# Attention and FFN layer on eight cores: norms of the queries through the query bank, six x buffers, rotation ahead of statistics

## The chip, the cores and the metric

The kernel runs on all eight NeuronCores of one Trainium2 chip. Each core works alone on its part: there is no exchange between cores. The metric is the device time of the slowest core in microseconds (us), before: a median of 1582.65 us over three runs.

## The reference, cut to what matters

```python
x = L0_attn_x                                   # [4, 2048, 2048] f32
x = x + attention(layernorm(x), w_aq, w_ak, w_av, w_ao)
x = x + ffn(layernorm(x), wq_gate, s_gate, wq_up, s_up, wq_down, s_down)

def attention(x, ...):                          # 4 key/value groups x 4 heads, head size 128
    q = rope(einsum('bim,ghmd->bghid', x, w_aq)); k = rope(einsum('bim,gmd->bgid', x, w_ak))
    v = einsum('bim,gmd->bgid', x, w_av)
    s = einsum('bghid,bgjd->bghij', q, k) / sqrt(128)    # causal mask, softmax over j
    return einsum('bghid,ghdm->bim', einsum('bghij,bgjd->bghid', softmax(s), v), w_ao)
```

The FFN is `down(silu(gate(x)) * up(x))` with integer weights less 128, times a scale for each row; its code isn't touched by the change.

## The kernel before, in words

Two cores share one sequence of 2048 rows. Each core computes keys and values of all 2048 rows and queries, attention, projection and FFN of its own 1024. PSUM has eight banks of 512 f32 columns. Each engine runs its own hand-written order of work, and semaphores tie them together.

**Stage A** (to about 199 us) works on 16 x tiles of 128 rows. SyncE loads tile t into one of four buffers `xst` (L207) and waits, from tile 4 on, until ScalarE has normalised tile t - 4. VectorE takes the statistics (`norm_x`, four `bn_stats` at L667 and two small operations), ScalarE turns them into a scale (L557, L560, L562) and writes the bf16 tile (`apply_x`, L570), TensorE transposes it (L310) and ScalarE copies it out (L577, `evict_xt`). The keys are 16 rounds (c, g): 16 matmuls (L330), ScalarE's square (L588), VectorE's rotation (`rope_k`: L693, L695, L698, L703), the norms (L318: a matmul with ones on the squares, into bank 6) and VectorE's maximum of them (L708, `max_k`). TensorE's key round i waits for the rotation of round i - 2, and the norms of round i - 1 wait for the maximum of round i - 2. The values (L345) follow one chunk of 512 rows later. On VectorE `rope_k(c, g)` begins with the statistics of x tile 4c + g + 6, and ends with the maximum of the round before. GpSimd issues the casting loads of weights: `wk` when x tile 1 and 3 have landed, `wv` (L264) when x tile 5 has.

**Attention** is a loop over 16 heads of 12 units. In unit U TensorE writes the scores of unit U (L399, two matmuls into a pair of banks 0 to 3), then weighs the values of unit U - 2 (L421) and sums the probabilities (L428), then runs a block of the next head's query projection into bank 7 (L362; four blocks for each half of 512 rows, units 0 to 3 and 4 to 7). ScalarE does the exponentials (L627) and copies the queries out of bank 7 (L601, units 4 and 8). VectorE multiplies masks (L783) and rotates the queries in pieces between them: of the second half, L693 in unit 8, L695 and L698 in unit 9, L703 in unit 10. GpSimd squares the queries (L273).

The exponential needs a bound of the scores: norms of the next head's queries (L378, two matmuls with ones), their maximum (L753, `max_q`), a product (L759), logarithm and exponential on ScalarE (L607, L609, `bound_q`), and a last product (L764, `bias_q`). Before, both norms are computed in unit 10 into a pair of the score banks, so the pairs swap their order at every head. These lines say it:

```python
elif u == 0:
    e.wait_ge(qmax_done, h + 1)                 # L392
elif u == 1 or (u == 11 and h + 1 < HEADS):
    e.wait_ge(exp_done, U)                      # L394
```

All other units wait for `exp_done` U - 1 alone. A projection, a second layer norm and the FFN (L495, L526) follow.

Of the kernel before, what the change touches and what calls it, by code (L numbers as in the profile page):

```python
# [37 lines left out]
def stage_a(T, K, V, Q, N):  # L38


    for t in range(4):
        T(t)
    for c in range(4):
        for g in range(G):
            K(c, g)
            if c < 3:
                T(4 * (c + 1) + g)
            if c:
                V(4 * (c - 1) + g)
    V(12)  # L50
    Q(0)
    V(13)
    Q(1)
    V(14)
    N(0)
    V(15)


ORDER = [(0, 0), (0, 3), (0, 1), (0, 2),
# [11 lines left out]
    return h, u, half, kp, max(0, 128 * (kp - 4 * half))  # L71


def score_banks(U):


    h, u = U // NH, U % NH
    return 2 * ((13 * h + u + (u == 11 and h + 1 < HEADS)) % 2)


def norm_banks(h):

    return 2 * ((13 * (h - 1) + 11) % 2) if h else 2


def build():
# [42 lines left out]

    wk = [at(f"a_wk{g}", 4 * g, [128, MCN * 128], BF16) for g in range(G)]  # L130
    wv = [at(f"a_wv{i}", 16 + 4 * i, [128, 4 * 512], BF16) for i in range(4)]
    xst = [at(f"a_xst{i}", (32, 40, 144, 152)[i], [128, M], F32) for i in range(4)]
    xln = [at(f"a_xln{i}", 190 + 4 * i, [128, M], BF16) for i in range(3)]
    xlT = [at(f"a_xlT{c}", 48 + 16 * c, [128, MCN * 512], BF16) for c in range(4)]
    KT = at("a_KT", 112, [128, G * T], BF16)
# [34 lines left out]
    def bankb(b):  # L170
# [1 line left out]

    const_in, tab_in, tab2_in, sc_in, eps_done = sems(
        nc, "const_in", "tab_in", "tab2_in", "sc_in", "eps_done")
    x_in = sems(nc, "x_in0", "x_in1", "x_in2", "x_in3")
    wk_in = sems(nc, *(f"wk_in{g}" for g in range(G)))
    wv_in = sems(nc, *(f"wv_in{i}" for i in range(4)))
    wq_in = sems(nc, *(f"wq_in{i}" for i in range(3)))
# [23 lines left out]

    def sync(y):
        def x_load(t):
            if t >= 4:
                y.wait_ge(xln_done, t - 3)
            y.dma_start(xst[t % 4].ap(), dx[t * 128:(t + 1) * 128, :]).then_inc(x_in[t % 4], 16)  # L207

        x_load(0)
        y.dma_start(ident.ap(), dident).then_inc(const_in, 16)  # L210
        y.dma_start(ones.ap(), dones).then_inc(const_in, 16)
        y.dma_start(mask.ap(), dmask).then_inc(const_in, 16)
        x_load(1)
        x_load(2)
        x_load(3)
        y.dma_start(cosT[0].ap(), dcos[:, 0:1024]).then_inc(tab_in, 16)
        y.dma_start(sinT[0].ap(), dsin[:, 0:1024]).then_inc(tab_in, 16)
        for t in range(4, NT):
            x_load(t)
            if t == 7:  # L220
                y.dma_start(cosT[1].ap(), dcos[:, 1024:2048]).then_inc(tab2_in, 16)
                y.dma_start(sinT[1].ap(), dsin[:, 1024:2048]).then_inc(tab2_in, 16)
                y.dma_start(sgt.ap(), dsg).then_inc(sc_in, 16)
                y.dma_start(sut.ap(), dsu).then_inc(sc_in, 16)
        y.wait_ge(pvz_mm, NU)
# [12 lines left out]
        y.wait_ge(t2_mm, 2 * OWN)
        y.dma_start(sdb.ap(), bass.AP(dsd.tensor, 0, [[0, 128], [1, M]])).then_inc(sd_in, 16)
        y.wait_ge(x2n_done, OWN)  # L240
        y.wait_ge(r_out[0], 16 * OWN // 2)
        y.wait_ge(r_out[1], 16 * OWN // 2)
        for t in range(OWN):
            y.dma_start(rsl[t].ap(), drbuf[t * 128:(t + 1) * 128, 0:512]).then_inc(rs_in[t], 16)
        for n in range(4 * OWN):
            mc4, t = n // OWN, n % OWN
            y.wait_ge(out_done, n + 1)
            y.dma_start(dout[t * 128:(t + 1) * 128, mc4 * 512:(mc4 + 1) * 512],
                        ost[t].ap()).then_inc(o_out[t], 16)
            if mc4 < 3:  # L250
                y.dma_start(rsl[t].ap(), drbuf[t * 128:(t + 1) * 128, (mc4 + 1) * 512:
                                               (mc4 + 2) * 512]).then_inc(rs_in[t], 16)
        for t in range(OWN):
            y.wait_ge(o_out[t], 16 * 4)

    def gpsimd(q):
# [12 lines left out]
        for h in range(HEADS):  # L269
            for n in (2 * h, 2 * h + 1):  # L270
                q.wait_ge(qcp_done, n + 1)
                q.wait_ge(n2q_mm, h)
                q.tensor_tensor(sqq[n % 2].ap(), qraw[n % 2].ap(), qraw[n % 2].ap(),  # L273
                                ALU.mult).then_inc(sqq_done, 1)
            q.wait_ge(q_mm, 2 * h + 2)
# [26 lines left out]
    def tensor(e):  # L302
# [50 lines left out]
        def queries(n, first, last):  # L353

            h, c = n // 2, n % 2
            if first == 0:
                if c == 0:
                    e.wait_ge(wq_in[h % 3], 16 * (h // 3 + 1))
                if n:
                    e.wait_ge(qcp_done, n)  # L360
            for mc in range(first, last):
                mm = e.matmul(bank(7), wq[h % 3].ap()[:, mc * 128:(mc + 1) * 128],  # L362
                              xlT[c].ap()[:, mc * 512:(mc + 1) * 512],
                              start=(mc == 0), stop=(mc == MCN - 1))
            if last == MCN:
                mm.then_inc(q_mm, 1)

        def norms_q(h):

            e.wait_ge(sqq_done, 2 * h + 2)  # L370
            if h:
                e.wait_ge(exp_done, NH * (h - 1) + 10)
            else:
                e.wait_ge(kr_step, 64)
                e.wait_ge(sqk_done, 16)
            b = norm_banks(h)
            for half in range(2):
                mm = e.matmul(bank(b + half), ones.ap(), sqq[half].ap(), start=True, stop=True)  # L378
            mm.then_inc(n2q_mm, 1)

        def scores(U):
            h, u, half, kp, c0 = unit(U)
# [3 lines left out]
            if U == 0:  # L386
                e.wait_ge(kr_step, 64)
                e.wait_ge(t_ev, 2 * NT)
            elif U == 1:
                e.wait_ge(qmax_done, 1)  # L390
            elif u == 0:
                e.wait_ge(qmax_done, h + 1)  # L392
            elif u == 1 or (u == 11 and h + 1 < HEADS):
                e.wait_ge(exp_done, U)  # L394
            else:
                e.wait_ge(exp_done, U - 1)
            b = score_banks(U)
            for j in range(2):
                mm = e.matmul(bank(b + j)[:, c0:512],  # L399
                              KT.ap()[:, g * T + j * 1024 + kp * 128:  # L400
                                      g * T + j * 1024 + (kp + 1) * 128],
                              qT[h % 2].ap()[:, half * 512 + c0:half * 512 + 512],
# [33 lines left out]
        for U in range(NU + 2):  # L436
# [5 lines left out]
            if h + 1 < HEADS:  # L442
                if u < len(QBLOCKS):
                    half, first, last = QBLOCKS[u]
                    queries(2 * h + 2 + half, first, last)
                if u == 10:
                    norms_q(h + 1)

        def project(k, p):

# [17 lines left out]
        def transpose_x2(k):  # L468
            e.wait_ge(x2n_done, k + 1)
            if k == 0:  # L470
                e.wait_ge(lnz_done, NQ)
                e.wait_ge(qcp_done, NQ)
            for i in range(2):
                if k:
                    e.wait_ge(t2_ev, 2 * k - 1 + i)
# [73 lines left out]
    def scalar(s):  # L549
# [15 lines left out]
        def apply_x(t):  # L565
            scale_and_offset(t, bn_step, rs_step)
            if t >= 3:
                s.wait_ge(t_mm, 2 * (t - 2))
            r = rst.ap()[:, (t % 3) * 4:(t % 3) * 4 + 4]
            s.activation(xln[t % 3].ap(), xst[t % 4].ap(), AF.Identity, bias=r[:, 2:3],  # L570
                         scale=r[:, 1:2]).then_inc(xln_done, 1)

        def evict_xt(t):
            c, j = t // 4, t % 4
            for i in range(2):
# [1 line left out]
                s.copy(bass.AP(xlT[c], 8 * i * 512 + j * 128,  # L577
                               [[MCN * 512, 128], [512, 8], [1, 128]]),
                       bankb(i)).then_inc(t_ev, 1)
            if t + 2 < NT:  # L580
                apply_x(t + 2)

        def square_k(c, g):
            i = 4 * c + g
# [31 lines left out]
        for U in range(NU + 2):  # L616
# [3 lines left out]
            if U < NU:  # L620
# [3 lines left out]
                if U >= 4:  # L624
                    s.wait_ge(pvz_mm, U - 3)
                n = 2 * (h % 2) + half
                s.activation(PT[U % 4].ap().rearrange("p (j q) -> p j q", j=2)[:, :, c0:512],  # L627
                             bank(score_banks(U), 2).rearrange("p (j q) -> p j q", j=2)[:, :, c0:512],
                             AF.Exp, bias=nbq.ap()[:, n:n + 1]).then_inc(exp_done, 1)
            if U >= 2 and (U - 2) % NH in (3, 11):  # L630
                hf = 2 * ((U - 2) // NH) + ((U - 2) % NH == 11)
# [31 lines left out]
    def vector(v):  # L663
# [14 lines left out]
                            ALU.mult).then_inc(bn, 1)  # L678

        def norm_x(t):  # L680
            v.wait_ge(x_in[t % 4], 16 * (t // 4 + 1))
            if t >= 3:
                v.wait_ge(xln_done, t - 2)
            for i in range(4):
                stats(xst[t % 4].ap(), t, i, bn_step)
            aggregate(t, bn_step)

        def rope_part(k, src, c, col, step, n):
# [24 lines left out]
                norm_x(t + 2)  # L713

        def rope_k(c, g):
            if c < 3 and 4 * c + g + 6 < NT:
                norm_x(4 * c + g + 6)
            i = 4 * c + g
            if i == 0:
                v.wait_ge(tab_in, 32)  # L720
# [5 lines left out]
            rope_add(KT.ap()[:, g * T + c * 512:g * T + (c + 1) * 512], kr_step, i)  # L726
            if i:
                max_k(i - 1)

        def after_v(t):  # L730
            if t == 12:
# [15 lines left out]
            else:  # L747
                rope_add(qT[(n // 2) % 2].ap()[:, (n % 2) * 512:(n % 2 + 1) * 512], qr_step, n)

        def max_q(h):  # L750
            v.wait_ge(n2q_mm, h + 1)
            qm = qmx.ap()[:, (h % 2) * 8:(h % 2) * 8 + 8]
            v.tensor_reduce(qm[:, 0:2], bank(norm_banks(h), 2).rearrange("p (j q) -> p j q", j=2),  # L753
                            AX.X, ALU.max).then_inc(qmax_done, 1)
            if h == 0:
                v.wait_ge(k2_step, 2)
            v.wait_ge(qmax_done, h + 1)
            g = h // 4
            v.tensor_scalar(qm[:, 2:4], qm[:, 0:2], k2s.ap()[:, 4 + g:5 + g], 1e-18,  # L759
                            ALU.mult, ALU.max).then_inc(qpr_done, 1)  # L760
# [30 lines left out]

        for U in range(NU + 2):
            h, u = U // NH, U % NH
            if h + 1 < HEADS and u == 11:
                max_q(h + 1)
            if U < NU:
                mask_diagonal(U)
            if U >= 2 and (U - 2) % NH in (3, 11):
# [172 lines left out]
```

## Time and profile before

| what | value |
|---|---|
| median of three runs | 1582.65 us (1582.0 to 1583.83) |
| the profiled execution, its own time | 1574.39 us |
| its longest span (core 3) | 1572.3 us |
| spans of the eight cores | 1568.3 to 1572.3 us |
| granted TensorE clock, mean over the span | 0.993 to 0.995 |
| TensorE busy | 1484.2 us, 94% |
| VectorE, ScalarE, GpSimd busy | 514.3, 416.5, 141.2 us |

The span runs from the first to the last instruction of a core, and 2.1 us of the execution lie outside the longest one. A granted clock of 1.0 is 2.4 GHz and one of 0.5 is 1.2 GHz. The profile is one execution; its rows below are of core 3, the slowest, where they don't name another.

### The profile page before, as it was taken

How to read it: one execution, taken by the hardware profiler on the slowest of the kernel's cores; microseconds unless marked ns; L12 is line 12 of the kernel's file. 1: busy time of each engine (PE TensorE's matmuls, PEld its weight loads, DVE VectorE, ACT ScalarE, POOL GpSimd, SP SyncE). 2: the span in 40 equal slices, each digit the busy share in tenths (PEclk: the TensorE clock that was granted, in tenths of full speed). 3: DMA queues.
4: the chain of work that ended last, by engine and by line, in shares of the span. 5: the costliest groups of instructions: out<-in, count | busy, mean ns of one | idle time of the engine just before them, and what ended most of it. 6: DMA issues, size and time to landing. Idle time of an engine off the chain costs nothing.

```text
span 1572.3 us, 19500 instructions; the slowest of 8 cores (1568.3 to 1572.3 us)
## 1 busy us (share of the span) xinstructions
PE 1484.2 (94%) x7344; PEld 693.4 (44%) x7344; DVE 514.3 (33%) x835; ACT 416.5 (26%) x542; POOL 141.2 (9%) x208
## 2 busy tenths in 40 slices
PE   1599999999999899999999999999999999999998
PEld 1245444444444444444444444444444444444443
DVE  3585445555555344311111111111111112221312
ACT  5565166666676433300000000000000000000000
POOL 0000021212211100000000000000001000100000
PEclk9889999999999999999999999999999999999999
DMA  9932023323210964264454444444445235757672
GB/s 245 240 109 41 4 51 55 54 55 54 40 29 1 172 203 153 98 138 70 79 81 71 77 80 74 74 81 77 71 81 88 46 54 101 154 116 147 129 131 67
DMA packets 40121, 145.08 MB, mean 92 GB/s; under 512 B 4960, under 2 KB 5088, under 8 KB 35808
## 3 DMA queue, kind: packets, MB, share of 16 engines
q0 software_dynamic: 24768, 90.19, 34.6%
q1 hardware_dynamic: 15264, 53.66, 10.8%
q8 instruction: 61, 1.00, 0.3%
q14 instruction: 28, 0.23, 0.1%
HBM read 217.23 MB, written 16.78 MB: 149 GB/s over the span
## 4 chain that ended last, share of the span: by engine, by line
PE 84%; DVE 5%; ACT 5%; DMA 4%; issue 2%; ACTq 0%; DVEq 0%; SPq 0%
PE ps L495 39%; PE ps L526 19%; PE ps L362 6%; PE ps L463 6%; DMA a_xst<-x_kv 4%; PE ps L345 4%; ACT a_PT L627 3%; PE ps L330 3%; PE ps L399 2%; PE ps L421 2%; PE ps L428 2%; DVE s_qmx L753 1%; DMA c_xo<-x_kv 1%; DVE a_t L698 1%; DVE a_t L695 1%
## 5 line engine op out<-in xcount | busy, mean ns | idle before, releaser
L495 PE MATMUL ps<-c_x2T,d_wt 128*128 128x512 bf16 x2816 | 608.1, 379 | 1.7 <-ACT c_x2T L651 1.7
L495 PEld LDWEIGHTS ps<-c_x2T,d_wt 128*128 128x128 bf16 x2816 | 275.5, 98 | 333.9 <-issue 1.9
L526 PE MATMUL ps<-e_wd,d_gu 128*128 128x512 bf16 x1408 | 304.1, 379 | 1.6 <-DVE d_gu L851 1.6
L851 DVE SCALAR_TENSOR_TENSOR d_gu<-ps,s_sut,d_gsil 128x1024 bf16<-128x1024 f32 x44 | 56.5, 1284 | 502.7 <-PE ps L495 502.7
L526 PEld LDWEIGHTS ps<-e_wd,d_gu 128*128 128x128 bf16 x1408 | 137.7, 98 | 168.0 <-issue 2.1
L660 ACT ACTIVATE d_gsil<-ps,s_sgt 128x1024 f32<-128x1024 f32 x44 | 49.1, 1117 | 545.1 <-PE ps L495 545.1
L627 ACT ACTIVATE a_PT<-ps,s_nbq 128x1024 bf16<-128x1024 f32 x192 | 172.3, 903 | 63.1 <-PE ps L399 53.3
L362 PE MATMUL ps<-a_xlT,a_wq 128*128 128x512 bf16 x512 | 130.3, 379 | 0.0
L399 PE MATMUL ps<-a_qT,a_KT 128*128 128x512 bf16 (+3 forms) x384 | 93.5, 325 | 27.4 <-DVE s_qmx L753 20.8
L463 PE MATMUL ps<-a_wo,a_oT 128*128 128x512 bf16 x512 | 111.8, 379 | 0.0
L291 POOL DMA_DIRECT2D d_wt<-w_gu x88 | 47.0, 537 | 646.9 <-PE ps L495 619.7
L844 DVE TENSOR_SCALAR e_wd<-e_wd 128x2048 bf16<-128x2048 bf16 x44 | 30.3, 695 | 199.9 <-DMA e_wd<-w_d 199.9
L421 PE MATMUL ps<-a_PT,a_VT 128*128 128x512 bf16 (+3 forms) x384 | 93.6, 325 | 0.3 <-DVE a_PT L783 0.3
L428 PE MATMUL ps<-a_PT,s_ones 128*128 128x512 bf16 (+3 forms) x384 | 93.7, 326 | 0.1
L273 POOL TENSOR_TENSOR a_sqq<-a_qraw 128x512 bf16<-128x512 f32 x32 | 48.7, 1522 | 308.6 <-ACT a_qraw L601 308.6
L463 PEld LDWEIGHTS ps<-a_wo,a_oT 128*128 128x128 bf16 x512 | 49.8, 98 | 58.8
L330 PE MATMUL ps<-a_xlT,a_wk 128*128 128x512 bf16 x256 | 64.0, 407 | 11.7 <-ACT a_xlT L577 10.1
L362 PEld LDWEIGHTS ps<-a_xlT,a_wq 128*128 128x128 bf16 x512 | 47.8, 98 | 49.5 <-issue 3.1
L399 PEld LDWEIGHTS ps<-a_qT,a_KT 128*128 128x128 bf16 x384 | 33.2, 97 | 80.1 <-issue 48.2
L783 DVE TENSOR_TENSOR a_PT<-a_PT,s_mask 128x256 bf16<-128x256 bf16 x128 | 37.3, 292 | 91.3 <-ACT a_PT L627 90.5
L345 PE MATMUL ps<-a_wv,a_xlT 128*128 128x512 bf16 x256 | 57.7, 379 | 0.0
L821 DVE TENSOR_SCALAR d_wt<-d_wt 128x2048 bf16<-128x2048 bf16 x88 | 56.7, 686 | 0.0
(63 smaller groups left out, 789.4 us busy)
## 6 DMA issues: line engine op xcount, KB each, us to landing
d_wt<-w_gu POOLq DMA_DIRECT2D x88, 512.0 KB, 5.2
e_wd<-w_d POOLq DMA_DIRECT2D x44, 512.0 KB, 5.6
a_xst<-x_kv SPq DMA_DIRECT2D x16, 1024.0 KB, 17.8
a_wq<-w_q POOLq DMA_DIRECT2D x16, 512.0 KB, 6.2
a_wo<-w_o POOLq DMA_DIRECT2D x16, 512.0 KB, 8.7
c_xo<-x_kv SPq DMA_DIRECT2D x8, 1024.0 KB, 7.8
r_buf<-c_rt SPq DMA_DIRECT2D x8, 1024.0 KB, 4.7
e_rsl<-r_buf SPq DMA_DIRECT2D x32, 256.0 KB, 8.0
```

The costliest lines, as they stand in the source:

```text
L330: mm = e.matmul(bank(2 + i % 2), wk[g].ap()[:, mc * 128:(mc + 1) * 128], xlT[c].ap()[:, mc * 512:(mc + 1) * 512], start=(mc == 0), stop=(m ...
L345: mm = e.matmul(bank(4 + t % 2), xlT[c].ap()[:, mc * 512 + j * 128:mc * 512 + (j + 1) * 128], wv[mc // 4].ap()[:, (mc % 4) * 512:(mc % 4 + ...
L362: mm = e.matmul(bank(7), wq[h % 3].ap()[:, mc * 128:(mc + 1) * 128], xlT[c].ap()[:, mc * 512:(mc + 1) * 512], start=(mc == 0), stop=(mc == ...
L399: mm = e.matmul(bank(b + j)[:, c0:512], KT.ap()[:, g * T + j * 1024 + kp * 128: g * T + j * 1024 + (kp + 1) * 128], qT[h % 2].ap()[:, half ...
L421: e.matmul(bank(4 + half)[:, c0:512], VT.ap()[:, (8 * j + kp) * 512 + g * 128:(8 * j + kp) * 512 + (g + 1) * 128], PT[U % 4].ap()[:, j * 5 ...
L428: mm = e.matmul(bank(6)[:, c0:512], ones.ap(), PT[U % 4].ap()[:, j * 512 + c0:(j + 1) * 512], start=(first and j == 0), stop=(last and j = ...
L463: mm = e.matmul(bank(n % 6), oT.ap()[:, h * 1024 + k * 128:h * 1024 + (k + 1) * 128], wo[h].ap()[:, p * 512:(p + 1) * 512], start=(h == 0) ...
L495: mm = e.matmul(bank(b0 + p), wt[(2 * hc + w) % 8].ap()[:, mc * 128:(mc + 1) * 128], x2T.ap()[:, mc * 1024 + p * 512:mc * 1024 + (p + 1) * ...
L526: return e.matmul(bank(t), guT[hc].ap()[:, t * 128:(t + 1) * 128], wd[i % 5].ap()[:, hh * 512:(hh + 1) * 512], start=(hc == 0), stop=(hc = ...
L627: s.activation(PT[U % 4].ap().rearrange("p (j q) -> p j q", j=2)[:, :, c0:512], bank(score_banks(U), 2).rearrange("p (j q) -> p j q", j=2) ...
L821: v.tensor_scalar(wt[i % 8].ap(), wt[i % 8].ap(), -128.0, None, ALU.add).then_inc(deq_done, 1)
L851: v.scalar_tensor_tensor(guT[hc].ap(), bank(6 if hc % 2 else 2, 2), sut.ap()[:, hc:hc + 1], gsil[hc % 2].ap(), ALU.mult, ALU.mult).then_in ...
```

## The change

Five edits are made. The norms of each half of the queries go into bank 7, one half after the other (`norms_q(n)` in units 9 and 10 of the attention loop), and VectorE reduces each half by itself (`max_q(n)` in units 10 and 11, ahead of that unit's mask); the scores keep a fixed alternation of their two bank pairs and no longer wait for the maxima. The x tiles have six buffers for the first six tiles; later tiles reuse four of them. ScalarE normalises x tile t + 1 instead of t + 2 after copying out tile t, from tile 4 on. The value weights wait for x tile 7, since `x_in[1]` at 32 now means that tile. On VectorE the statistics of x tile 4c + g + 6 stand behind the rotation and the maximum instead of ahead of them. Stage A ends in V(14), N(0), V(15), N(1) instead of V(14), N(0), V(15).

```diff
+def x_place(t):
+
+    if t < 6:
+        return t, 1, None
+    return (t - 6) % 4, (t - 6) // 4 + 2, t - 6 if t < 10 else t - 4
...
-            if t >= 4:
-                y.wait_ge(xln_done, t - 3)
+            i, _, held = x_place(t)
+            if held is not None:
+                y.wait_ge(xln_done, held + 1)
...
-                q.wait_ge(n2q_mm, h)
+                if h:
+                    q.wait_ge(n2q_mm, n - 1)
...
-                if n:
+                if c:
                     e.wait_ge(qcp_done, n)
+                elif n:
+                    e.wait_ge(qmax_done, n)
...
+        def norms_q(n):
+            e.wait_ge(sqq_done, n + 1)
+            if n % 2:
+                e.wait_ge(qmax_done, n)
             else:
+                e.wait_ge(qcp_done, n + 2)
+            e.matmul(bank(7), ones.ap(), sqq[n % 2].ap(), start=True, stop=True).then_inc(n2q_mm, 1)
...
             elif U == 1:
-                e.wait_ge(qmax_done, 1)
-            elif u == 0:
-                e.wait_ge(qmax_done, h + 1)
-            elif u == 1 or (u == 11 and h + 1 < HEADS):
-                e.wait_ge(exp_done, U)
+                e.wait_ge(sqk_done, 16)
             else:
                 e.wait_ge(exp_done, U - 1)
...
-                if u == 10:
-                    norms_q(h + 1)
+                if u in (9, 10):
+                    norms_q(2 * h + 2 + (u == 10))
...
-            if t + 2 < NT:
+            if t < 3:
                 apply_x(t + 2)
+            elif 4 <= t < NT - 1:
+                apply_x(t + 1)
...
         def rope_k(c, g):
-            if c < 3 and 4 * c + g + 6 < NT:
-                norm_x(4 * c + g + 6)
...
+            if c < 3 and 4 * c + g + 6 < NT:
+                norm_x(4 * c + g + 6)
...
-            v.tensor_reduce(qm[:, 0:2], bank(norm_banks(h), 2).rearrange("p (j q) -> p j q", j=2),
-                            AX.X, ALU.max).then_inc(qmax_done, 1)
+            v.tensor_reduce(qm[:, n % 2:n % 2 + 1], bank(7), AX.X, ALU.max).then_inc(qmax_done, 1)
+            if n % 2 == 0:
+                return
...
-            if h + 1 < HEADS and u == 11:
-                max_q(h + 1)
+            if h + 1 < HEADS and u in (10, 11):
+                max_q(2 * h + 2 + (u == 11))
```

## Rows read from the trace of the kernel before

**Rows 1.** Page, costly groups: busy us, mean ns of one, idle before.

```profile
L362 PE MATMUL ps<-a_xlT,a_wq 128*128 128x512 bf16 x512 | 130.3, 379 | 0.0
```

**Rows 2.** Who waited for whom: us in total, times, longest us.

```profile
PE ps L399 <- DVE s_qmx L753: 20.8, 15, 1.5
PE ps L318 <- DVE s_kmx L708: 15.7, 2, 13.5
```

**Rows 3.** One stretch: PE, PEld, DVE, ACT, POOL busy, PEclk, DMA share, GB/s.

```profile
5.00:76.00 71.00, 28.69 (x178) 16.14 (x178) 33.11 (x65) 37.86 (x52) 4.38 (x8) 0.93 1.01 254
```

**Rows 4.** Timeline, stage A: start us, us, engine, line, operation, [idle before <-releaser].

```profile
53.68 1.91 ACT L577 COPY a_xlT<-ps 128x1024 bf16<-128x1024 bf16 x2
59.85 5.30 PE L330 MATMUL ps<-a_xlT,a_wk 128*128 128x512 bf16 x16
...
71.87 2.47 DVE L667 BATCH_NORM_STATS2 s_bn<-a_xst 128x6 f32<-128x512 f32 x4 [13.29 <-DMA a_xst<-x_kv]
...
76.20 2.10 ACT L570 ACTIVATE a_xln<-a_xst,s_rst 128x2048 bf16<-128x2048 f32 x1
...
77.84 0.68 DVE L708 TENSOR_REDUCE s_kmx<-ps 128x1 f32<-128x512 f32 x1
...
78.67 0.59 PE L318 MATMUL ps<-a_sqk,s_ones 128*128 128x512 bf16 x1 [13.52 <-DVE s_kmx L708]
...
82.49 5.93 PE L330 MATMUL ps<-a_xlT,a_wk 128*128 128x512 bf16 x16 [1.52 <-DVE a_t L693]
...
88.47 1.06 PE L310 MATMUL ps<-s_ident,a_xln 128*128 128x128 bf16 x16
```

**Rows 5.** DMA issues, x tiles 8 (at 40.06) and 12 (78.36): KB, us to landing.

```profile
a_xst<-x_kv SPq DMA_DIRECT2D x1, 1024.0 KB, 31.7
...
a_xst<-x_kv SPq DMA_DIRECT2D x1, 1024.0 KB, 4.6
```

**Rows 6.** Timeline, one change of heads (units 8 to 11, then 0 to 2).

```profile
232.94 0.59 PE L399 MATMUL ps<-a_qT,a_KT 128*128 128x512 bf16 x2
...
233.78 3.13 ACT L627 ACTIVATE a_PT<-ps,s_nbq 128x1024 bf16<-128x1024 f32 x3
...
235.88 0.29 DVE L783 TENSOR_TENSOR a_PT<-a_PT,s_mask 128x256 bf16<-128x256 bf16 x1 [1.12 <-ACT a_PT L627]
...
236.34 0.59 PE L378 MATMUL ps<-a_sqq,s_ones 128*128 128x512 bf16 x2
236.92 0.68 DVE L698 TENSOR_TENSOR a_t<-a_qraw,a_sin 64x512 f32<-64x512 f32 x1
...
237.06 0.59 PE L399 MATMUL ps<-a_qT,a_KT 128*128 128x512 bf16 x2
...
238.31 1.22 DVE L753 TENSOR_REDUCE s_qmx<-ps 128x2 f32<-128x1024 f32 x1
...
239.68 0.59 PE L399 MATMUL ps<-a_qT,a_KT 128*128 128x512 bf16 x2 [1.38 <-DVE s_qmx L753]
...
240.89 1.12 ACT L627 ACTIVATE a_PT<-ps,s_nbq 128x1024 bf16<-128x1024 f32 x1 [0.42 <-DVE s_nbq L764]
...
244.21 0.49 PE L399 MATMUL ps<-a_qT,a_KT 128*128 128x384 bf16 x2
```

**Rows 7.** Timeline, the first head's units 0 to 2.

```profile
198.78 0.59 PE L399 MATMUL ps<-a_qT,a_KT 128*128 128x512 bf16 x2
...
200.39 1.48 ACT L627 ACTIVATE a_PT<-ps,s_nbq 128x1024 bf16<-128x1024 f32 x2 [0.37 <-PE ps L399]
...
201.65 0.48 PE L399 MATMUL ps<-a_qT,a_KT 128*128 128x384 bf16 x2 [0.22 <-ACT a_PT L627]
```

**Rows 8.** Key norms of round 1: core 3, then core 4 with a window's clock.

```profile
58.73 0.38 PE L318 MATMUL ps<-a_sqk,s_ones 128*128 128x512 bf16 x1 [2.16 <-DVE s_kmx L708]
...
59.99 0.38 PE L318 MATMUL ps<-a_sqk,s_ones 128*128 128x512 bf16 x1 [1.76 <-DVE s_kmx L708]
...
60.00:64.00 4.00, 4.00 (x31) 2.33 (x32) 0.00 (x0) 2.78 (x4) 0.00 (x0) 1.00 1.00 169
```

More of the change, by code:

```diff
@@ L56, in stage_a @@
     V(15)
+    N(1)
 ORDER = [(0, 0), (0, 3), (0, 1), (0, 2),
@@ L71, in unit @@
     return h, u, half, kp, max(0, 128 * (kp - 4 * half))
[L74 to L83, printed above, removed]
+def x_place(t):
+    if t < 6:
+        return t, 1, None
+    return (t - 6) % 4, (t - 6) // 4 + 2, t - 6 if t < 10 else t - 4
 def build():
@@ L131, in build @@
     wv = [at(f"a_wv{i}", 16 + 4 * i, [128, 4 * 512], BF16) for i in range(4)]
-    xst = [at(f"a_xst{i}", (32, 40, 144, 152)[i], [128, M], F32) for i in range(4)]
+    xst = [at(f"a_xst{i}", (32, 40, 144, 152, 96, 104)[i], [128, M], F32) for i in range(6)]
     xln = [at(f"a_xln{i}", 190 + 4 * i, [128, M], BF16) for i in range(3)]
@@ L174, in build @@
         nc, "const_in", "tab_in", "tab2_in", "sc_in", "eps_done")
-    x_in = sems(nc, "x_in0", "x_in1", "x_in2", "x_in3")
+    x_in = sems(nc, *(f"x_in{i}" for i in range(6)))
     wk_in = sems(nc, *(f"wk_in{g}" for g in range(G)))
@@ L204, in x_load @@
         def x_load(t):
-            if t >= 4:
-                y.wait_ge(xln_done, t - 3)
-            y.dma_start(xst[t % 4].ap(), dx[t * 128:(t + 1) * 128, :]).then_inc(x_in[t % 4], 16)
+            i, _, held = x_place(t)
+            if held is not None:
+                y.wait_ge(xln_done, held + 1)
+            y.dma_start(xst[i].ap(), dx[t * 128:(t + 1) * 128, :]).then_inc(x_in[i], 16)
         x_load(0)
@@ L366, in queries @@
                 mm.then_inc(q_mm, 1)
[L368 to L372, printed above, removed]
-            else:
[L374 to L379, printed above, removed]
+        def norms_q(n):
+            e.wait_ge(sqq_done, n + 1)
+            if n % 2:
+                e.wait_ge(qmax_done, n)
+            else:
+                e.wait_ge(qcp_done, n + 2)
+            e.matmul(bank(7), ones.ap(), sqq[n % 2].ap(), start=True, stop=True).then_inc(n2q_mm, 1)
         def scores(U):
@@ L389, in scores @@
             elif U == 1:
-                e.wait_ge(qmax_done, 1)
-            elif u == 0:
-                e.wait_ge(qmax_done, h + 1)
-            elif u == 1 or (u == 11 and h + 1 < HEADS):
-                e.wait_ge(exp_done, U)
+                e.wait_ge(sqk_done, 16)
             else:
                 e.wait_ge(exp_done, U - 1)
-            b = score_banks(U)
             for j in range(2):
-                mm = e.matmul(bank(b + j)[:, c0:512],
+                mm = e.matmul(bank(2 * (U % 2) + j)[:, c0:512],
                               KT.ap()[:, g * T + j * 1024 + kp * 128:
@@ L471, in transpose_x2 @@
                 e.wait_ge(lnz_done, NQ)
-                e.wait_ge(qcp_done, NQ)
+                e.wait_ge(qmax_done, NQ)
             for i in range(2):
@@ L569, in apply_x @@
             r = rst.ap()[:, (t % 3) * 4:(t % 3) * 4 + 4]
-            s.activation(xln[t % 3].ap(), xst[t % 4].ap(), AF.Identity, bias=r[:, 2:3],
+            s.activation(xln[t % 3].ap(), xst[x_place(t)[0]].ap(), AF.Identity, bias=r[:, 2:3],
                          scale=r[:, 1:2]).then_inc(xln_done, 1)
@@ L627, in scalar @@
                 s.activation(PT[U % 4].ap().rearrange("p (j q) -> p j q", j=2)[:, :, c0:512],
-                             bank(score_banks(U), 2).rearrange("p (j q) -> p j q", j=2)[:, :, c0:512],
+                             bank(2 * (U % 2), 2).rearrange("p (j q) -> p j q", j=2)[:, :, c0:512],
                              AF.Exp, bias=nbq.ap()[:, n:n + 1]).then_inc(exp_done, 1)
@@ L680, in norm_x @@
         def norm_x(t):
-            v.wait_ge(x_in[t % 4], 16 * (t // 4 + 1))
+            buf, fills, _ = x_place(t)
+            v.wait_ge(x_in[buf], 16 * fills)
             if t >= 3:
@@ L684, in norm_x @@
             for i in range(4):
-                stats(xst[t % 4].ap(), t, i, bn_step)
+                stats(xst[buf].ap(), t, i, bn_step)
             aggregate(t, bn_step)
@@ L748, in part_q, with max_q @@
                 rope_add(qT[(n // 2) % 2].ap()[:, (n % 2) * 512:(n % 2 + 1) * 512], qr_step, n)
-        def max_q(h):
-            v.wait_ge(n2q_mm, h + 1)
+        def max_q(n):
+            h = n // 2
+            v.wait_ge(n2q_mm, n + 1)
             qm = qmx.ap()[:, (h % 2) * 8:(h % 2) * 8 + 8]
-            v.tensor_reduce(qm[:, 0:2], bank(norm_banks(h), 2).rearrange("p (j q) -> p j q", j=2),
-                            AX.X, ALU.max).then_inc(qmax_done, 1)
+            v.tensor_reduce(qm[:, n % 2:n % 2 + 1], bank(7), AX.X, ALU.max).then_inc(qmax_done, 1)
+            if n % 2 == 0:
+                return
             if h == 0:
                 v.wait_ge(k2_step, 2)
-            v.wait_ge(qmax_done, h + 1)
+            v.wait_ge(qmax_done, n + 1)
             g = h // 4
```

## The prediction

> **What bounds the kernel now.** I read the page first: TensorE is busy for 94% of the span, at full clock but for the first slices. Then the list of waits, because an engine this full gains by nothing but shorter waits of its own. Two concern the changed code [rows 2]: 15 waits of the scores for the maximum of the query norms, 20.8 us together, and 15.7 us of key norms waiting for a maximum of keys, nearly all of it one wait of 13.5 us. Then the timeline of stage A and of one change of heads, and the windows and single DMA issues of stage A.
>
> In stage A the 16 DMA engines are full from 5 to 76 us (share 1.01, 254 GB/s) [rows 3]. X tile 8 is issued at 40.06 and lands 31.7 us later, at 71.8; tile 12, alone, lands in 4.6 us [rows 5]. VectorE stands in the statistics of tile 8 from 58.6 to 71.87, and the rotation of key round 2 and the maximum of round 1 (77.84) are queued behind. So TensorE, through with key round 2 near 65, idles 13.52 us until 78.67 [rows 4]. Tiles 4 to 7 are in SBUF by 51.8; their work isn't what is missing.
>
> At a change of heads TensorE waits for four things. Of a period of 21.24 us, 19.0 is matmuls (0.22 us for each of 512 columns: one lasts 0.379, a pair 0.59 [rows 1, 6]). The rest is the wait for L753 (1.38 as the profile counts it, 1.55 from start to start) and two of 0.3 us before the scores of units 11 and 1, which wait for the exponential just before them. What sets L753 isn't the norms' matmuls (236.34): VectorE first needs exponential 9, then the mask (235.88), L695, L698 (236.92) and L703, and starts the maximum at 238.31 [rows 6].
>
> **Stage A, rotation first.** Key round 3, the transposes of tile 7 and key round (1, 0) need only tiles up to 7 and maxima up to round 1, which now stand ahead of tile 8 on VectorE. They run while tile 8 is in flight. Would they be done in time? ScalarE now normalises tile t + 1 after copying out t, a chain of 1.9 (copies) + 1.2 + 2.1 us per tile [rows 4]. From 48.3 that puts the transposes of 5 at 53.5, 6 at 59.3, 7 near 65.2, copied out at 68; key round (1, 0) ends at 72 to 74. That costs nothing while it is under 78.7, a cover of over 4 us.
>
> The maximum of round 2 is behind tile 8 on VectorE, at the same distance (statistics, rotation, maximum: 71.8 to 78.5). So the norms after round (1, 0) start at 78.67, where the norms after round 2 started before, and the transposes of tile 8 follow at 78.9; its normalised rows are there at 78.3 [rows 4]. Before, they came at 88.47. That is 9.6 us earlier. From it goes the clock: before, round (1, 0) started at 82.49 at the lower level, and its 16 matmuls took 5.93 us where full clock takes 3.6 [rows 4], 2.3 us lost. TensorE will have idled again before 78.67, so this loss moves to tile 8's transposes and the first values. 9.6 - 2.3 = **7.3 us gained**; bounds 9.6 (clock kept up) and 6.4 (the transposes lose 0.85 too, as those at 79.05 did). After that a round is 8.0 us of matmuls before and after, ScalarE's next tile is ready some 1.6 us ahead, and VectorE needs 6.6 us per round.
>
> **Six buffers and value weights.** Counted at 0. The six buffers issue tiles 4 to 9 earlier, but into a queue that never runs dry and keeps its order [rows 3]. Weights held back by some 2 us of DMA time swap places with bytes of x within the same full stretch; tile 8 stays within 0.5 us of 71.8. The cover is that values start at 80.8 and the last of `wv`, landed at 68.6 before, needs until 72. Bounds: nothing lost; at most tile 8 so early that round (1, 0) sets the pace, 4.7 us gained.
>
> Perfetto Trace Analysis of the Trainium skill (Optimization Strategy) says that the same gap again and again on the engine that should be full can mean too few buffers for the next tile. By that rule the buffers would bring those 4.7 us and the time would be 1566.6; rows 3 speak against it, since the DMA engines had no idle time to fill.
>
> **The change of heads.** Removed: the wait for L753 and both 0.3 us waits. Added: the norms of the second half wait for the maximum of the first, because both use bank 7. Where does that maximum stand? On VectorE behind L695 and L698 of unit 9, and these behind mask 9 and exponential 9. L698 starts at 236.92, the next operation 0.60 to 0.72 later, a maximum of 512 columns takes 0.68 (L708 [rows 4]), the signal 0.15: norms of the second half at 238.40 (bounds 238.27 to 238.47). TensorE is ready for them at 236.50: one norm inserted before scores 10, everything else as before. So it waits 1.9 us (about 1.75 as the profile counts). Behind this instruction are scores 11, and behind them ScalarE's exponential 11 and both maxima's chain.
>
> From there the matmuls up to scores 2 of the next head need 5.50 us: norm 0.22, scores 11 0.43, weights and sums of unit 9 0.65, scores 0 0.43, unit 10 0.86, four query matmuls 0.86, scores 1 0.11, unit 11 0.86, five queries 1.08. Scores 2 at 243.90, before 244.21 [rows 6]. Is anything later than this? Exponential 11 runs from 239.4 to 240.5, the bound's chain takes 0.9 more (as before, from L607 to exponential 0), exponential 0 ends at 242.5: in time by 1.2 us. So 0.31 us per head, 15 times: **4.7 us gained** (bounds 3.6 and 6.6). The 2.2 us idle of a period becomes 1.9; the wait isn't removed but moved.
>
> **The start of attention.** The second norm is now behind the last values, at 198.57, its maximum from 199.1 to 199.8. From the end of a maximum to exponential 0 are 1.36 us (239.53 to 240.89 [rows 6]): 201.1, before 200.39; scores 2 follow 1.26 later as before [rows 7]. **0.7 us lost**, once.
>
> Sum: -7.3 + 0.7 - 4.7 = -11.3 us. The profiled execution took 1574.4 us, so it would be 1563.1. The median of the runs shown is 1582.65, 8.3 us above the profiled one; I take the difference over unchanged: **1571.3 us**.
>
> **Rivals.**
> - *No wait takes the place of the old one.* If the first maximum came before 236.5, scores 2 would be at 241.98, 2.23 us per head or 33.4 us, 28.7 more than I count: 1542.6. For it: the 20.8 us are there [rows 2]. Against: the order on VectorE, with mask 9 at 235.88 and two rotations before the maximum. 4%.
> - *Slower: the clock falls at every change of heads.* In stage A of core 3 a TensorE idle of 2.16 us [rows 8] was followed by key round 2 at the lower level: 5.30 us [rows 4], 1.7 lost. On core 4 the idle was 1.76 us and the clock stayed at 1.00 [rows 8]. My new wait is one of 1.75, before it was 1.38 and 0.3 nearby with the clock at 1.00. At 1.7 us a head 15 heads cost 25: 1597. It decides from 7 heads on. 9%. TensorE: Matmul & The Clock Gate of the Trainium skill (A second HAM failure mode: psum-queue depth-cycling) describes short idles between groups of matmuls that cycle through banks as enough for the clock to fall and rise over and over; that is this case. The trace agrees for 2.16 us and not for 1.76.
> - *Stage A gains nothing*, because the longer chain on ScalarE, or weights that now collide with tile 8, delay its transposes by 7 us or more: 1578.6. The cover of 4 us speaks against. 10%.
> - *Tile 8 comes early* through the buffers or the held weights: up to 4.7 us more, 1566.6. 7%.
>
> **How the numbers follow.** My forecast has 70%, with its own range of 1567 to 1574 (the bounds of its terms add up to -15.5 and -9.3 us). A measurement of this kernel can tell about 0.2%, 3.2 us. The range 1563 to 1578 takes in the early tile 8 and most of a stage A that gains nothing; outside are the first two rivals in the main. Faster: 69 of my 70, both early cases (4 + 7), 6 of 10 of stage A's rival (it gains 4 us) and 1 of the clock's: 87%. Same: 6%. Slower: 7%.
>
> **What would show it.** Per step: (1) the 13.5 us wait of L318 for L708 shrinks to one of 4 to 7 us, after key round (1, 0) instead of round 2, and still ends near 78.7; (2) the transposes of tile 8 near 79 and those of tile 9 near 89; (3) tile 8 landing near 71.8; (4) a new group, norms of the queries waiting for their maximum, 15 times about 1.75 us, 26 us together, and none of scores waiting for a maximum; (5) a period of 20.9 us; (6) granted clock 1.00 from 90 us on. Wrong would be: norms waiting under 1 us, the clock at 0.5 inside attention, tile 8 landing before 68 or after 74, or ScalarE's copy of tile 7 after 73.

## The result, and the profile after

The changed kernel took 1571.45 us, the median of four executions (1570.21 to 1573.49); the kernel before took 1583.24 us beside it. The ratio is 0.9929, 95% interval 0.991 to 0.9949: faster by about 11.8 us. The prediction was 1571.3 us.

The profiled execution (1570.21 us) was 4.2 us shorter than that of before (1574.39), while the medians are 11.8 us apart. Cores 4 to 7 had a granted clock of 0.989 to 0.994 in all four executions, against 0.995 or more on cores 0 to 3, and in the profiled one they lost about 4 us in the down stage (308 instead of 303.7 us), which the profile of no later kernel shows. So I compare stages, core by core:

| stage, mean of the eight cores | before | after |
|---|---|---|
| start of attention (first score matmul) | 196.9 us (194.9 to 198.8) | 187.5 us (183.2 to 192.3) |
| attention, first to last score matmul | 331.8 us | 328.4 us |
| from there to the first FFN matmul | 120.9 us | 120.7 us on cores 0 to 3, 123.9 on 4 to 7 |
| down stage | 303.7 us | 303.7 us on cores 0 to 3, 307.9 on 4 to 7 |

The list of waits of the slowest core (7): us in total, times, longest us.

```profile
PE ps L376 <- DVE s_qmx L749: 27.2, 15, 1.9
...
PE ps L343 <- DMA a_wv<-w_v: 5.8, 2, 4.7
PE ps L391 <- ACT a_PT L621: 2.0, 5, 0.7
```

The two waits of [rows 2] are gone. The first line is the new one at the changes of heads: 15 times 1.81 us, the norms of the second half (L376) waiting for the maximum of the first (L749). The second was not expected: values (L343) waiting for the value weights. Stage A on core 7, TensorE's timeline (columns as in [rows 4]):

```profile
68.69 3.61 PE L328 MATMUL ps<-a_xlT,a_wk 128*128 128x512 bf16 x16 [1.93 <-DVE a_t L688]
72.14 0.38 PE L316 MATMUL ps<-a_sqk,s_ones 128*128 128x512 bf16 x1
72.36 1.06 PE L308 MATMUL ps<-s_ident,a_xln 128*128 128x128 bf16 x16
73.25 1.89 PE L343 MATMUL ps<-a_wv,a_xlT 128*128 128x512 bf16 x8
76.25 1.02 PE L343 MATMUL ps<-a_wv,a_xlT 128*128 128x512 bf16 x4 [1.11 <-DMA a_wv<-w_v]
81.94 1.87 PE L343 MATMUL ps<-a_wv,a_xlT 128*128 128x512 bf16 x4 [4.67 <-DMA a_wv<-w_v]
83.60 5.44 PE L328 MATMUL ps<-a_xlT,a_wk 128*128 128x512 bf16 x16
88.88 0.38 PE L316 MATMUL ps<-a_sqk,s_ones 128*128 128x512 bf16 x1
89.09 1.06 PE L308 MATMUL ps<-s_ident,a_xln 128*128 128x128 bf16 x16
```

The norms that follow key round (1, 0) (L316, 72.14; they are those of the round before it) don't wait, and the transposes of tile 8 come at 72.36, 14.4 us before those of the same core in the kernel before (86.72; core 3's are in [rows 4]). Then the first values stop twice for weights still in flight, and the key round behind runs at the lower clock (5.44 us for 3.6). On core 3 the transposes of tile 8 are at 69.66, the wait for the weights is 3.70 us, and tile 9's transposes come at 83.22. The cause is in the single DMA issues of core 3: x tile 8, issued at 22.36, then the last of the value weights, issued at 48.8 (KB, us to landing).

```profile
a_xst<-x_kv SPq DMA_DIRECT2D x1, 1024.0 KB, 33.1
...
a_wv<-w_v POOLq DMA_DIRECT2D x1, 512.0 KB, 28.1
```

Tile 8 lands at 55.5, before it was 71.8 [rows 5]. The last value weights land at 76.9, before 68.6. In the mean of the eight cores tile 8 lands at 57.5 (before 69.8) and the last value weights at 78.8 (before 66.8).

A change of heads on core 7, first TensorE, then VectorE (lines that answer to [rows 6]):

```profile
249.96 0.38 PE L376 MATMUL ps<-a_sqq,s_ones 128*128 128x512 bf16 x1
250.17 0.59 PE L391 MATMUL ps<-a_qT,a_KT 128*128 128x512 bf16 x2
...
253.43 0.38 PE L376 MATMUL ps<-a_sqq,s_ones 128*128 128x512 bf16 x1 [1.80 <-DVE s_qmx L749]
253.71 0.59 PE L391 MATMUL ps<-a_qT,a_KT 128*128 128x512 bf16 x2
```

```profile
251.16 0.69 DVE L690 TENSOR_TENSOR a_t<-a_qraw,a_sin 64x512 f32<-64x512 f32 x1
251.88 0.69 DVE L693 TENSOR_TENSOR a_t<-a_qraw,a_sin 64x512 f32<-64x512 f32 x1
252.59 0.69 DVE L749 TENSOR_REDUCE s_qmx<-ps 128x1 f32<-128x512 f32 x1
```

The first norm is through near 250.3, but its maximum stands behind L690 and L693 and starts at 252.59; 0.15 us after its end the second norm starts. The same norm of the head before starts at 232.42, so the period is 21.01 us.

### The profile page after: what moved, and what is told of

Read it like the earlier page. It is cut to its first block, busy times and chain, and to the rows that moved or that the text cites. A ratio compares the mean times of both kernels' runs of the same rounds, so it can differ in the third digit from the quotient of the medians.

```text
span 1568.5 us, 19559 instructions; the slowest of 8 cores (1554.5 to 1568.5 us)
## 1 busy us (share of the span) xinstructions
PE 1484.1 (95%) x7344; PEld 697.2 (44%) x7344; DVE 518.5 (33%) x851; ACT 412.4 (26%) x542; POOL 140.2 (9%) x208
## 4 chain that ended last, share of the span: by engine, by line
PE 87%; DMA 5%; ACT 3%; DVE 3%; issue 1%; SPq 0%; ACTq 0%; POOL 0%; DVEq 0%; POOLq 0%
PE ps L487 39%; PE ps L518 20%; PE ps L362 7%; PE ps L455 6%; PE ps L343 3%; PE ps L413 3%; PE ps L420 3%; PE ps L391 3%; PE ps L328 3%; DMA a_xst<-x_kv 2%; ACT a_PT L621 2%; DMA a_wv<-w_v 2%; DMA c_xo<-x_kv 1%; DVE s_qmx L749 1%; DVE a_t L693 1%
## 5 line engine op out<-in xcount | busy, mean ns | idle before, releaser
L518 PE MATMUL ps<-e_wd,d_gu 128*128 128x512 bf16 x1408 | 308.2, 383 | 1.6 <-DVE d_gu L848 1.6
L343 PE MATMUL ps<-a_wv,a_xlT 128*128 128x512 bf16 x256 | 59.6, 386 | 5.8 <-DMA a_wv<-w_v 5.8
L391 PEld LDWEIGHTS ps<-a_qT,a_KT 128*128 128x128 bf16 x384 | 36.9, 97 | 41.9 <-issue 4.2
```

Source lines behind the costliest of these rows:

```text
L343: mm = e.matmul(bank(4 + t % 2), xlT[c].ap()[:, mc * 512 + j * 128:mc * 512 + (j + 1) * 128], wv[mc // 4].ap()[:, (mc % 4) * 512:(mc % 4 + ...
L391: mm = e.matmul(bank(2 * (U % 2) + j)[:, c0:512], KT.ap()[:, g * T + j * 1024 + kp * 128: g * T + j * 1024 + (kp + 1) * 128], qT[h % 2].ap ...
L518: return e.matmul(bank(t), guT[hc].ap()[:, t * 128:(t + 1) * 128], wd[i % 5].ap()[:, hh * 512:(hh + 1) * 512], start=(hc == 0), stop=(hc = ...
```

## The experiments

Twelve kernels were run. Start of attention and length of attention (first to last score matmul) are means of the eight cores of one profiled execution, in us; ratios are against the kernel before, run beside each (its medians: 1573.1 to 1574.7 us).

| kernel | start | attention | median | ratio [95%] |
|---|---|---|---|---|
| norms_only | 195.9 | 328.4 | 1571.62 | 0.9994 [0.9983, 1.0004] |
| stage_only | 187.4 | 331.6 | 1565.63 | 0.9956 [0.994, 0.9972] |
| rot_apply | 187.9 | 331.6 | 1566.07 | 0.9954 [0.9932, 0.9977] |
| rot_alone | 212.9 | 331.6 | 1591.65 | 1.0115 [1.0086, 1.0145] |
| apply_alone | 196.8 | 331.6 | 1574.62 | 1.0001 [0.9991, 1.0011] |
| scales_late | 194.9 | 331.6 | 1572.87 | 0.9994 [0.9983, 1.0005] |
| wv_at5 | 188.4 | 328.4 | 1565.61 | 0.9941 [0.9919, 0.9964] |
| four_buf | 187.1 | 328.4 | 1564.85 | 0.9941 [0.9918, 0.9963] |
| max_late | 189.4 | 355.4 | 1592.33 | 1.0115 [1.0099, 1.0131] |
| max_early | 187.3 | 299.3 | 1535.25 | 0.9762 [0.974, 0.9784] |
| best_wv7 | 187.2 | 299.3 | 1534.09 | 0.9745 [0.9729, 0.976] |
| best_wv6 | 181.9 | 299.3 | 1530.9 | 0.9726 [0.9709, 0.9744] |

### Which part gives what

**norms_only**: the new norms and maxima; buffers, both orders and the start of `wv` as before.

> Only the edits of the norms (bank 7, one half after the other, fixed score banks, V(15) before N(1)); x buffers, value weights, ScalarE's order and VectorE's order in stage A as before. Theory 1 (the wait moves: the second norm stands 1.8 us behind the first maximum, 15 times): first to last score matmul 328.4 us where before has 331.7, start of attention unchanged within 0.5 us, time 3 to 4 us less, ratio 0.9975 to 0.9985. Rival (the 20.8 us of waits are won): 20 us or more less, ratio under 0.988.

**stage_only**: the kernel before with the four edits of stage A, norms as before.

> Only the four edits of stage A; norms of the queries as before. Theory 1: the first score matmul comes 9 to 10 us earlier in the mean over the cores (187.5 where before has 196.9, as in the changed kernel), attention as long as before (331.7 us), time 9 us less, ratio 0.994. Rival (much of stage A's gain comes with the new norms): under 6 us less.

The edits of stage A give the whole gain at the start (9.5 us; 9.4 in the whole change), those of the norms the whole gain in attention (3.4 us in both). That norms_only starts 1.0 us earlier has no reason in its edits: tile 8 landed 0.8 us earlier in the mean of the cores, with the same loads in the same order. So a difference of 1 us at the start can't be told. The time of norms_only fell by only 1 us: of the 4.3 us that the mean core had gained when attention ended, 1.3 went before the first FFN matmul (122.1 us from there, before 120.9), and the slowest core sets the time. Its ratio of 0.9994, with no change inside the interval, falls short of the 0.9975 to 0.9985 that I expected.

### Stage A: the orders

**rot_apply**: the kernel before with both orders, but four buffers and `wv` after tile 5.

```diff
-            if t + 2 < NT:
+            if t < 3:
                 apply_x(t + 2)
+            elif 4 <= t < NT - 1:
+                apply_x(t + 1)
...
         def rope_k(c, g):
-            if c < 3 and 4 * c + g + 6 < NT:
-                norm_x(4 * c + g + 6)
...
+            if c < 3 and 4 * c + g + 6 < NT:
+                norm_x(4 * c + g + 6)
```

> Of stage A's edits only VectorE's and ScalarE's order: four x buffers and value weights at x tile 5 as before, norms as before. The recorded theory for stage A (rotation ahead of statistics, x tile 8 still landing near 71.8 and setting the transposes of tile 8 near 79): the key norms wait 4 to 7 us after key round (1, 0), first score matmul 7.3 us earlier than before, ratio 0.995. Rival (the loads make the gain, not the order): under 3 us, ratio over 0.998.

TensorE's timeline on core 3; x tile 8 landed at 69.1 here:

```profile
66.79 3.61 PE L330 MATMUL ps<-a_xlT,a_wk 128*128 128x512 bf16 x16 [1.93 <-ACT a_xlT L577]
76.09 0.59 PE L318 MATMUL ps<-a_sqk,s_ones 128*128 128x512 bf16 x1 [5.69 <-DVE s_kmx L710]
76.47 1.91 PE L310 MATMUL ps<-s_ident,a_xln 128*128 128x128 bf16 x16
78.17 3.97 PE L345 MATMUL ps<-a_wv,a_xlT 128*128 128x512 bf16 x16
...
85.65 1.06 PE L310 MATMUL ps<-s_ident,a_xln 128*128 128x128 bf16 x16
```

This is the mechanism as predicted: key round (1, 0) runs while tile 8 is in flight, the norms behind it wait 5.69 us, and their wait ends 7.0 us after the landing (predicted 78.67 - 71.8 = 6.9). It gives 9.0 us.

**rot_alone** and **apply_alone**: one order each, the `rope_k` half and the `apply_x` half of the diff above.

> The kernel before with VectorE's order alone changed (rotation and maximum ahead of the statistics); ScalarE still normalises tile t + 2 after copying out t. Theory C (both orders are needed): ScalarE stands in the normalising of tile 8 before it has squared key round 3 and copied out tile 7, so key round (1, 0) still comes after tile 8; the gain is that of key round 3 alone, 2 to 4 us. Rival: the same gain as with both orders, 7 us.

> The kernel before with ScalarE's order alone: x tile t + 1 instead of t + 2 is normalised after copying out tile t, from tile 4 on. My theory: VectorE still has the maximum of key round 1 behind the statistics of x tile 8, so the wait of the key norms stays above 10 us and attention starts within 1 us of where it did (196.8 us, mean of the cores); ratio 0.999 to 1.001. The rival: ScalarE's order alone carries the gain of stage A and attention starts 5 us or more earlier (ratio 0.997 or less).

My expectation for the rotation alone was wrong in sign. The waits of its core 3:

```profile
PE ps L330 <- ACT a_xlT L577: 22.0, 3, 9.8
...
PE ps L318 <- DVE s_kmx L708: 15.8, 6, 5.5
```

ScalarE still normalises tile t + 2 before the next copy, and the statistics it needs now stand behind VectorE's rotation, which stands behind TensorE's key round, which waits for ScalarE's copy: start 16 us later. ScalarE's order alone does nothing (maximum of round 1 still behind tile 8: waits of 11.8 us on core 3, 15.5 on core 4). Only both together break the ring.

### Stage A: who shares the queues with tile 8

**wv_at5** (`wv` released by tile 5) and **four_buf** (four buffers, `wv` still held for tile 7), each on the changed kernel:

```diff
-        q.wait_ge(x_in[1], 32)
+        q.wait_ge(x_in[5], 16)
```

```diff
-    if t < 6:
-        return t, 1, None
-    return (t - 6) % 4, (t - 6) // 4 + 2, t - 6 if t < 10 else t - 4
+    return t % 4, t // 4 + 1, t - 4 if t >= 4 else None
...
-        q.wait_ge(x_in[1], 32)
+        q.wait_ge(x_in[3], 32)
```

With four buffers `x_in[3]` at 32 is tile 7.

> The changed kernel with the value weights issued when x tile 5 has landed, as before. Theory A (holding the weights back lets the tables, the scales and tile 8 pass them): tile 8 lands near 70 again instead of 55, the wait for value weights disappears, the key norms wait for tile 8 instead, and the first score matmul comes near 190 (7 us before the kernel before, 2 us after the changed one). Rival B (the six buffers bring tile 8 early): tile 8 lands before 62 as in the changed kernel.

> The changed kernel with four x buffers, value weights still held for x tile 7. Theory A: the x queue never runs dry, so tile 8 lands within 2 us of the changed kernel's (55.5 on core 3) and the start of attention is the same within 1 us; time the same. Rival B (buffers matter): tile 8 lands 5 us later or more and the start is 3 us later or more.

The landing of tile 8 tells them apart. Core 3, first wv_at5 (issued at about 24), then four_buf (issued at 40.26, landing at 57.7):

```profile
a_xst<-x_kv SPq DMA_DIRECT2D x1, 1024.0 KB, 46.9
```

```profile
a_xst<-x_kv SPq DMA_DIRECT2D x1, 1024.0 KB, 17.4
```

Without the hold tile 8 lands near 71 although six buffers let it be issued 16 us earlier; with the hold and four buffers it lands at 57.7, with six at 55.5. In the mean of the eight cores it lands at 69.3 in wv_at5, 56.7 in four_buf and 57.5 in the changed kernel. So the early landing comes from the held weights, and the buffers are worth nothing; core 3's 2 us are of that core alone. Of the start of attention neither is worth 1 us: with the hold the values wait for their weights, without it the key norms wait for tile 8 (6.7 us on core 0 of wv_at5). Perfetto Trace Analysis of the Trainium skill (Optimization Strategy), weighed ahead of the result, offers too few buffers as a reason for a gap that comes again; here the trace speaks for the queue's load, not for the number of buffers.

**scales_late**: the kernel before with the two small loads of FFN scales (22 KB each) behind x tile 15.

```diff
-                y.dma_start(sgt.ap(), dsg).then_inc(sc_in, 16)
-                y.dma_start(sut.ap(), dsu).then_inc(sc_in, 16)
+        y.dma_start(sgt.ap(), dsg).then_inc(sc_in, 16)
+        y.dma_start(sut.ap(), dsu).then_inc(sc_in, 16)
         y.wait_ge(pvz_mm, NU)
```

> The kernel before with one difference: the two loads of FFN scales (22 KB each in rows of 176 bytes) are issued after x tile 15 instead of ahead of x tile 8. Theory A2 (a load of small rows, sharing with the casting weights, costs as much as a large one: 5 us each in the kernel before): tile 8 lands 5 to 9 us earlier than 71.8 and the first score matmul comes 4 to 8 us earlier, ratio 0.995 to 0.997. Rival (bytes alone count): tile 8 and the time the same within 1 us.

Tile 8 landed at 66.9 on core 3, 4.9 us earlier. But in the mean of the eight cores it landed at 68.2, before 69.8, and norms_only, with the loads of before, has 69.0: by these means 44 KB in small rows cost 1 to 2 us, which isn't clear of what one execution's landings differ by. The start gained 2.0 us and the time 0.9, with no change inside the interval. My theory of 5 us or more isn't borne out.

### The change of heads: where the first maximum stands

**max_early**: both maxima one unit earlier in VectorE's list, the first ahead of mask 9 and of L690 and L693, the second ahead of the last rotation of unit 10. **max_late**: the first maximum behind that last rotation (unit 10 has no mask).

```diff
-            if h + 1 < HEADS and u in (10, 11):
-                max_q(2 * h + 2 + (u == 11))
+            if h + 1 < HEADS and u in (9, 10):
+                max_q(2 * h + 2 + (u == 10))
```

```diff
-            if h + 1 < HEADS and u in (10, 11):
-                max_q(2 * h + 2 + (u == 11))
+            if h + 1 < HEADS and u == 11:
+                max_q(2 * h + 3)
...
                 elif u == 10:
                     part_q(3, b)
+                    max_q(a)
```

> The changed kernel with both maxima one unit earlier on VectorE: that of the first half ahead of mask 9, that of the second ahead of the last rotation piece. Theory 1 (the new wait comes from VectorE's order alone): the norms of the queries wait under 0.2 us each, a change of heads takes 19.1 us instead of 21.0, first to last score matmul near 300 us, time 26 to 29 us under the changed kernel, near 1544, ratio 0.974 to 0.977. Rival a (ScalarE's chain of exponentials and the bound is next, at once): 10 us or less under the changed kernel. Rival b (mask 9 is delayed and holds the weights): attention no shorter.

> The changed kernel with the maximum of the first half one piece later on VectorE, behind the last rotation of unit 10. If the wait of the second norm is set by where this maximum stands, it grows from 1.8 to about 2.5 us, 15 times, and attention (first to last score matmul, 328.4 us) takes 338 to 339 us; the time is 10 us above that of the changed kernel, still with a granted clock of 1.00 in attention. The rival, that idles of TensorE of over 2 us are answered by the lower clock here as in stage A (2.16 us there): the clock in attention falls below 0.98 and attention takes 355 us or more.

A change of heads in max_early, core 3, TensorE and VectorE:

```profile
239.11 0.38 PE L376 MATMUL ps<-a_sqq,s_ones 128*128 128x512 bf16 x1
...
240.62 0.38 PE L376 MATMUL ps<-a_sqq,s_ones 128*128 128x512 bf16 x1
```

```profile
239.60 0.69 DVE L749 TENSOR_REDUCE s_qmx<-ps 128x1 f32<-128x512 f32 x1 [0.73 <-PE ps L376]
240.21 0.28 DVE L780 TENSOR_TENSOR a_PT<-a_PT,s_mask 128x256 bf16<-128x256 bf16 x1
240.52 0.69 DVE L690 TENSOR_TENSOR a_t<-a_qraw,a_sin 64x512 f32<-64x512 f32 x1
```

The maximum now starts right behind its norm, the second norm comes 1.51 us after the first (3.47 in the changed kernel) and waits for nothing; attention is 29.0 us shorter. VectorE's work is the same, only its order differs.

In max_late the wait is 0.68 us longer, as the first theory has it, but attention is 27.0 us longer, as the rival has it. The second norms on its core 6, TensorE's timeline, and the clock of 4 us behind the first two of them (columns as in [rows 3]; the clock is the third number from the end):

```profile
209.48 0.38 PE L376 MATMUL ps<-a_sqq,s_ones 128*128 128x512 bf16 x1 [2.48 <-DVE s_qmx L749]
...
231.17 0.38 PE L376 MATMUL ps<-a_sqq,s_ones 128*128 128x512 bf16 x1 [2.48 <-DVE s_qmx L749]
...
254.53 0.38 PE L376 MATMUL ps<-a_sqq,s_ones 128*128 128x512 bf16 x1 [2.48 <-DVE s_qmx L749]
```

```profile
209.50:213.50 4.00, 4.00 (x22) 2.03 (x23) 1.39 (x4) 2.54 (x5) 0.00 (x0) 1.00 1.06 138
231.20:235.20 4.00, 4.00 (x12) 1.69 (x13) 1.38 (x4) 1.87 (x4) 0.00 (x0) 0.57 1.10 135
```

Behind the first wait the clock stays at 1.00 and the period is 21.69 us, which is 21.01 + 0.68. Behind the second it is 0.57 and the period 23.36, 1.67 us more. Of the 14 periods of this core 4 are near 21.7 and 10 near 23.4: 15 x 0.68 + 10 x 1.68 = 27.0, as measured.

### Putting it together

**best_wv7** and **best_wv6**: max_early, with the scales late, the late tables after x tile 9, and `wv` held for tile 7 or 6.

```diff
-            if t == 7:
+            if t == 9:
...
-        q.wait_ge(x_in[1], 32)
+        q.wait_ge(x_in[0], 32)
```

> Three edits on the changed kernel: both maxima of the query norms one piece earlier (as in max_early), the late halves of the rotation tables issued after x tile 9 instead of 7, and the FFN's scales behind x tile 15; value weights held for x tile 7. My theory: less stands beside x tile 8 and the value weights in the queues, so the wait of the values for them (3.7 us on core 3) goes to under 1.5 us and attention starts at 181 to 184 us instead of 187.3; time 3 to 6 us below max_early, ratio 0.972 to 0.974. The rival: the bytes in all set the landing of the value weights, the wait stays at 3 us or more and the ratio is that of max_early, 0.976.

> As best_wv7, but the value weights held for x tile 6 instead of 7. Theory: the weights land some 3 us earlier and x tile 8 up to 3 us later; the wait of the values for the weights is under 0.5 us, and attention starts within 2 us of best_wv7. If the landing of the weights was what set the pace there, this one is 1 to 3 us faster; if tile 8 takes their place as the bound, it is equal or slower by up to 2 us.

best_wv7 missed: its `wv` went out at 50.18 on core 3 (46.41 in max_early), because tile 7 landed later, the values wait 4.2 us, and attention starts where it did. In the mean of the eight cores tile 7 landed 1.2 us later, tile 8 4.8 us earlier (52.4), and the last value weights at 78.9, where max_early has 79.0: what sets the start didn't move. Why tile 7 is later isn't settled. best_wv6 issues `wv` at 45.78 and gained more than expected:

```profile
71.48 2.75 PE L343 MATMUL ps<-a_wv,a_xlT 128*128 128x512 bf16 x12
74.83 1.02 PE L343 MATMUL ps<-a_wv,a_xlT 128*128 128x512 bf16 x4 [0.60 <-DMA a_wv<-w_v]
75.69 3.62 PE L328 MATMUL ps<-a_xlT,a_wk 128*128 128x512 bf16 x16
```

On core 3 the wait for the weights is 0.60 us, and the key round behind it runs at full clock (3.62 us). Start 181.9 us. At 0.9726 [0.9709, 0.9744] it is the fastest of all, 43 us below the kernel before.

## Why the prediction was right, and where not

- **The time** (1571.3 for 1571.45) and the sum (-11.3 for -11.8) came out, but by the stages the parts were -9.4 and -3.4 on the mean core, -12.8 in all, and the metric follows the slowest. On core 7, slowest after, attention ended 9.8 us before it did on core 3, slowest before. The starts spread over 9.1 us instead of 3.9, and the latest start (core 7) is that of the latest value weights (81.8); how much of the spread the change makes is open, as norms_only, with stage A as before, has 6.3 and max_early, with the new one, 4.6. The whole change was timed only beside executions of before near 1583 us; four_buf, the nearest kernel, gave 0.9941 [0.9918, 0.9963] beside 1573.8 us. That is 9.3 us, the least that my bounds add up to. The later medians of before, 1573.1 to 1574.7, are its profiled time, so the 8.3 us that I added aren't the kernel's. The exactness of the absolute number is luck for the most part.
- **Rotation first, -7.3:** right in mechanism, small by 1.7. rot_apply gave 9.0, inside my bounds. Tile 8 was 2.7 us earlier there on core 3 (0.8 in the mean of the cores), everything behind it as laid out.
- **Six buffers and value weights, 0: the step that failed.** "Weights held back by some 2 us of DMA time swap places with bytes of x [...]; tile 8 stays within 0.5 us of 71.8." They were held from 39.6 to 47.3, 7.7 us, tile 8 landed at 55.5, and the cover ("values start at 80.8 and the last of `wv` [...] needs until 72") was taken against a date that the early tile itself moved. On core 3 the values had use for the last of the weights at 73.3 and got it at 77.0, on core 7 only at 81.9. The early tile, a rival with 7%, did happen; its gain was eaten by the weights, so the net (start 187.5 against 187.9 for rot_apply) looks like the 0 that I wrote: the right size for a wrong reason. My own sign of being wrong, tile 8 landing before 68, did appear. Of what would show the steps, (1) and (3) are therefore wrong, (2) is right only for core 7's tile 9 (89.09; core 3's is at 83.22).
- **Change of heads, -4.7:** the new wait was named and sized, 27.2 us in 15 for 26. The second norm starts 0.15 us after the end of a maximum behind L690 and L693, as worked out. The period is 21.01 for 20.9 and for the 21.24 of before. Over the whole of attention 0.27 us are gained per head, (3.4 + 0.65) / 15, for 0.31.
- **Start of attention, +0.7:** first scores to scores of unit 2 take 3.52 us on core 3 (185.52 to 189.04), before 2.87 [rows 7]: +0.65.
- **The clock rival** didn't happen at 1.81 us (1.00 on core 7 from 200 to 500 us), but max_late shows that it is real, with my price of 1.7 per fall. Between 1.81 and 2.48 us nothing was tried at a change of heads; in stage A an idle of 1.93 us was followed by the lower clock on some cores (below), so the margin may have been thin. TensorE: Matmul & The Clock Gate of the Trainium skill (A second HAM failure mode: psum-queue depth-cycling) describes such repeated falls, there for groups of matmuls that cycle through banks. The trace agrees for idles of 2.48 us between norms that share one bank, and not for those of 1.81.
- **The rival that no wait replaces the old one** was priced at 28.7 us; max_early, which makes it true, gave 29.0.

## What to carry to other kernels

When a shared buffer replaces one wait by another, write down the position of the releasing instruction in its own engine's order and ask what it costs to move it: here one unit earlier was worth 29 us, and one piece later cost 27 (10 of it the longer wait, 17 the clock), where the whole change gave 9 to 12. Two orders on two engines can be worth nothing or worse one by one and only work together. A transfer that is held back speeds up the next one in the other queue, so its own deadline has to be checked again with the new dates; and the slowest core can gain less than the mean.

## What the runs showed of the hardware

- Equal idles of TensorE needn't be followed by equal clocks. In stage A key round (1, 0) waits 1.93 us for a rotation. In one execution of max_early it then took 3.61 us on core 3, at a granted clock of 1.00, and 6.35 us on core 1, at 0.52 (67 to 73 us), each for its 16 matmuls. (On cores 2 and 4 the trace lacks the record of one matmul there, which makes the same idle look like 2.14 to 2.35 us.) At the changes of heads in max_late 2.48 us was followed by the lower clock in 10 of 14 periods of core 6, and in the changed kernel 1.81 us in none.
- Tile 8's 1 MB landed at 69.3 us in the mean of the cores when the casting weight loads were issued from 39.2 us (wv_at5), and at 57.5 when they were issued from 48.4 (the changed kernel).
